# Factorisation loop of a convolution and NNMF block: filler matmuls and a clamp removed, shifts, residuals and low parts dealt to other engines

**Trace summary.** The page is one execution under the profiler, slowest core; times in us unless marked ns, Lnnn a source line. Parts: engine busy times, 40 slices in busy tenths (PEclk is TensorE's granted clock), DMA queues, the critical chain, the costliest instruction groups (busy, mean ns, idle before and its releaser), DMA issues. The chain is left out here.

```text
span 1084.2 us, 26571 instructions; the slowest of 8 cores (1053.1 to 1084.2 us)
## 1 busy us (share of the span) xinstructions
PE 975.8 (90%) x10396; PEld 695.5 (64%) x10396; DVE 852.9 (79%) x1424; ACT 446.9 (41%) x678; POOL 378.5 (35%) x388
## 2 busy tenths in 40 slices
PE   2799898899799999999899989999999999898897
PEld 1344343344587878777787877777777788777433
DVE  7775678887688888888888887688888788687577
ACT  1563443322344444444444443444444344342273
POOL 6644333411023333333333332233333233332056
PEclk9899899999899999999999998899999899899899
DMA  3222010121344445544444444344444344344401
GB/s 54 24 59 66 8 51 8 45 48 49 98 114 121 133 136 142 139 135 137 138 138 137 137 129 115 100 127 128 133 125 130 105 134 133 100 129 116 99 15 44
DMA packets 125755, 107.95 MB, mean 100 GB/s; under 512 B 38425, under 2 KB 121657, under 8 KB 125634
## 3 DMA queue, kind: packets, MB, share of 16 engines
q1 hardware_dynamic: 77730, 61.80, 23.4%
q10 hardware_dynamic: 47904, 44.46, 12.7%
HBM read 7.48 MB, written 6.60 MB: 13 GB/s over the span
## 5 line engine op out<-in xcount | busy, mean ns | idle before, releaser
L309 POOL TENSOR_TENSOR nn_hs<-lo_hf,nn_hs 128x512 f16<-128x512 f32 x96 | 126.1, 1314 | 442.1 <-ACT nn_hs L339 442.1
L501 PE MATMUL nn_P<-nn_hs,fw_w 128*64 128x256 f16 x1728 | 235.1, 274 | 33.9 <-DMA nn_hk<-nn_hs 21.2
L502 PE MATMUL nn_P<-nn_hk,fw_w 128*64 128x288 f16 x1728 | 253.9, 291 | 0.0
L520 PE MATMUL nn_P<-nn_nk,ho_stage 128*64 128x256 f16 x1800 | 235.9, 276 | 13.0 <-issue 10.4
L521 PE MATMUL nn_P<-nn_ns,ho_stage 128*64 128x256 f16 x1800 | 238.5, 277 | 0.0
L520 PEld LDWEIGHTS nn_P<-nn_nk,ho_stage 128*64 128x64 f16 x1800 | 187.2, 111 | 44.8 <-issue 37.8
L501 PEld LDWEIGHTS nn_P<-nn_hs,fw_w 128*64 128x64 f16 x1728 | 170.3, 109 | 67.8 <-issue 60.0
L326 ACT ACTIVATE nn_yy<-nn_yw 128x612 f32<-128x612 f32 x150 | 106.5, 710 | 246.4 <-DVE nn_yw L380 239.2
L521 PEld LDWEIGHTS nn_P<-nn_ns,ho_stage 128*64 128x64 f16 x1800 | 186.9, 110 | 0.0
L502 PEld LDWEIGHTS nn_P<-nn_hk,fw_w 128*64 128x64 f16 x1728 | 172.2, 110 | 0.9
L339 ACT ACTIVATE nn_hs<-lo_hf 128x512 f16<-128x512 f32 x144 | 90.8, 631 | 158.7 <-DVE lo_hf L433 124.0
(11 more groups left out here) (243 smaller groups left out, 1429.5 us busy)
## 6 DMA issues: line engine op xcount, KB each, us to landing
nn_nk<-nn_ns ACTq DMA_DIRECT2D x300, 76.5 KB, 2.4
nn_nk<-nn_ns SPq DMA_DIRECT2D x300, 72.2 KB, 2.0
nn_hk<-nn_hs SPq DMA_DIRECT2D x288, 72.0 KB, 2.1
nn_hk<-nn_hs ACTq DMA_DIRECT2D x288, 68.0 KB, 2.3
at_x<-in_x SPq DMA_DIRECT2D x4, 384.0 KB, 4.2
x_scratch<-ho_x SPq DMA_DIRECT2D x8, 192.0 KB, 2.4
lo_xt<-x_scratch SPq DMA_DIRECT2D x16, 96.0 KB, 2.0
h_scratch<-lo_hf SPq DMA_DIRECT2D x6, 256.0 KB, 3.0
```

Of the source, the lines that this page charges most:

```text
L309: e.tensor_tensor(hs[lane(i)][:, part(p, 1), 0:A_COLS], hf[lane(i)][:, unit(p), :], hs[lane(i)][:, part(p, 0), 0:A_COLS], ALU.subtract).th ...
L501: e.matmul(out[LOWER, 1:BC, rows_of(a)], w1[:, wp, a, g, LOWER], straight, start=new, stop=False, skip_group_check=True)
L502: mm = e.matmul(out[UPPER, :, rows_of(a)], w1[:, wp, a, g, UPPER], skewed, start=new, stop=False, skip_group_check=True)
L520: e.matmul(out[LOWER, :], w2[:, wp, a, g, LOWER], blocks(nk)[:, 0:AC, rows_of(a)], start=new, stop=False, skip_group_check=True)
```

**Starting point.**

| what | before |
| --- | --- |
| time, median of 3 runs | 1073.8 us (1069.25 to 1078.02) |
| span of the profiled execution, slowest core (core 7) | 1084.2 us |
| spans of its other cores | 1053.1 to 1066.8 us |
| busy share of that span, PE / DVE / ACT / POOL | 90% / 79% / 41% / 35% |
| mean granted TensorE clock of core 7 | 0.964 |

**Reference program.**

```python
def nnmf_conv(x, w):
    wp = jnp.abs(w)
    wp = wp / jnp.maximum(wp.sum(axis=(1, 2, 3), keepdims=True), EPS)
    wt = transpose_kernel(wp, HEADS)
    x = x / jnp.maximum(x.sum(axis=1, keepdims=True), EPS)
    cout = wp.shape[0]
    h = jnp.full((x.shape[0], cout, x.shape[2], x.shape[3]), 1.0 / cout, x.dtype)

    def step(h, _):
        recon = conv2d(h, wt, HEADS)
        nu = x / jnp.maximum(recon, EPS)
        h = h * conv2d(nu, wp, HEADS)
        h = h / jnp.maximum(h.sum(axis=1, keepdims=True), EPS)
        return (h, None)
    h, _ = lax.scan(step, h, None, length=ITERS)   # ITERS = 25
    return h
...
x_norm = layernorm_cf(x, g1, b1)
x = x + nnmf_conv(jnp.maximum(x_norm, EPS), Wc)
```

**Modification.** All of it is in the factorisation.

- TensorE: all filler matmuls go. The correlation of unit 1 (low part) of the iteration before comes ahead of the reconstruction of unit 0, and `sum_sofar` comes ahead of the reconstruction of unit 2.
- The clamp of the sums, an instruction of its own ahead of the reciprocal, becomes a minimum in the widening behind it; the reciprocal reads the sums from PSUM.
- GpSimd computes the residuals of units 1 and 2 and the low part of unit 1; VectorE keeps the residual of unit 0 and takes the low parts of units 0 and 2. Before, VectorE had all three residuals and the low part of unit 1, GpSimd the low parts of units 0 and 2. The partial sums on GpSimd are at other places of its list.
- Of the 24 shift DMAs, SyncE's queue issues 15 and ScalarE's 9, in another order; before it was 12 and 12.
- ScalarE waits for the clearing of the edges before its list. `nu_back` becomes one semaphore per unit.

```diff
@@ -203,17 +203,18 @@
         acc = [sb(f"acc{c}", [128, A_COLS]) for c in range(LANES)]
         POS_TILES, PIXELS = A_COLS // 128, PX * PY
         sx = sb("sx", [128, A_COLS])
-        sc, si = (sb(n, [128, POS_TILES * PIXELS]) for n in ("sc", "si"))
+        si = sb("si", [128, POS_TILES * PIXELS])
         P1 = [ctx.enter_context(nc.psum_tensor(f"nn_P1{i}", [128, 2, 512], F32)) for i in (0, 1)]
         P2 = ctx.enter_context(nc.psum_tensor("nn_P2", [128, 2, 512], F32))
         PS = ctx.enter_context(nc.psum_tensor("nn_PS", [128, 2, 512], F32))
         SUMS, SPREAD = PS[:, 0, 0:POS_TILES * PIXELS], PS[:, 1, 0:A_COLS]
 
         cleared, go = map(sem, ("cleared", "go"))
-        recon, weighed, logged, nu_hi, nu_back, nu_lo = map(sem, ("recon", "weighed", "logged", "nu_hi", "nu_back", "nu_lo"))
+        recon, weighed, logged, nu_hi, nu_lo = map(sem, ("recon", "weighed", "logged", "nu_hi", "nu_lo"))
+        nu_back = [sem(f"nu_back{p}") for p in range(UNITS3)]
         ratio, h_raw, h_norm, h_hi = map(sem, ("ratio", "h_raw", "h_norm", "h_hi"))
         h_lo = [sem(f"h_lo{p}") for p in range(UNITS3)]
-        summed, total, s_clamp, s_inv, s_spread = map(sem, ("summed", "total", "s_clamp", "s_inv", "s_spread"))
+        summed, total, s_inv, s_spread = map(sem, ("summed", "total", "s_inv", "s_spread"))
         s_wide = sem("s_wide")
         part_copied = [[[sem(f"copied{d}{c}{p}") for p in range(UNITS3)] if (d, c) != (0, 0) else ho.first_copied for c in range(LANES)] for d in (0, 1)]
         block = ctx.enter_context(nc.Block())
@@ -227,8 +228,6 @@
         last = lambda i: i >= SLOTS - LANES
         unit = lambda p: slice(2 * p, 2 * p + 2)
         part = lambda p, d: slice(4 * p + 2 * d, 4 * p + 2 * d + 2)
-        both = lambda t, c, q, p: t[c][(LOWER, UPPER)[q], 4 * p:4 * p + 4, :].rearrange("p g n -> p (g n)")
-
         half = lambda t, c, q, p, d: t[c][(LOWER, UPPER)[q], part(p, d), :].rearrange("p g n -> p (g n)")
 
         def at(b, lag):
@@ -267,6 +266,7 @@
                 shift = (BLOCK_B, 0)[q]
                 e.dma_start(half(nk, lane(i), q, p, d)[:, 0:2 * B_COLS - shift], half(ns, lane(i), q, p, d)[:, shift:]).then_inc(part_copied[d][lane(i)][p], 16)
 
+
             @only
             def skew_h_part(e, i, p, d, q):
                 if not last(i):
@@ -277,10 +277,12 @@
             sp.wait_ge(cleared, 3 * LANES + 2)
 
             def step(b):
-                skew_h_part(sp, at(b, 2), 1, 1, 0); skew_nu_part(sp, at(b, 1), 2, 1, 0); skew_h_part(sp, at(b, 2), 2, 0, 0)
-                skew_h_part(sp, at(b, 2), 2, 1, 0); load_x2(sp, b); skew_nu_part(sp, at(b, 0), 0, 0, 0); skew_nu_part(sp, at(b, 0), 1, 0, 0)
-                skew_nu_part(sp, at(b, 0), 0, 1, 0); skew_nu_part(sp, at(b, 0), 2, 0, 0); skew_h_part(sp, at(b, 1), 0, 0, 0)
-                skew_nu_part(sp, at(b, 0), 1, 1, 0); skew_h_part(sp, at(b, 1), 0, 1, 0); skew_h_part(sp, at(b, 1), 1, 0, 0)
+                skew_h_part(sp, at(b, 2), 0, 0, 0); skew_h_part(sp, at(b, 2), 0, 0, 1); skew_h_part(sp, at(b, 2), 0, 1, 1)
+                skew_h_part(sp, at(b, 2), 1, 0, 1); skew_h_part(sp, at(b, 2), 1, 1, 0); skew_nu_part(sp, at(b, 1), 2, 1, 1)
+                skew_h_part(sp, at(b, 2), 2, 0, 1); skew_h_part(sp, at(b, 2), 2, 1, 1); load_x2(sp, b)
+                skew_nu_part(sp, at(b, 0), 0, 0, 1); skew_nu_part(sp, at(b, 0), 0, 0, 0); skew_nu_part(sp, at(b, 0), 0, 1, 0)
+                skew_nu_part(sp, at(b, 0), 0, 1, 1); skew_nu_part(sp, at(b, 0), 1, 1, 1); skew_nu_part(sp, at(b, 0), 2, 0, 1)
+                skew_nu_part(sp, at(b, 0), 1, 1, 0)
             for b in range(SLOTS + DEPTH):
                 step(b)
             for c in range(LANES):
@@ -294,6 +296,20 @@
         def _(pool):
 
             @only
+            def residual(e, i, p):
+                y = yw[lane(i)][p][:, :, :]
+                need(e, nu_hi, 3 * i + p + 1)
+                e.tensor_tensor(y, y, ns[lane(i)][:, part(p, 0), :], ALU.mult).then_inc(nu_back[p], 1)
+
+
+            @only
+            def low(e, i, p):
+                if not last(i):
+                    need(e, h_hi, 3 * i + p + 1)
+                    e.tensor_tensor(hs[lane(i)][:, part(p, 1), 0:A_COLS], hf[lane(i)][:, unit(p), :], hs[lane(i)][:, part(p, 0), 0:A_COLS], ALU.subtract).then_inc(h_lo[p], 1)
+
+
+            @only
             def add(e, i, g):
                 need(e, h_raw, 3 * i + g // 2 + 1)
                 if g > 1:
@@ -301,24 +317,16 @@
                 a, h = acc[lane(i)], hf[lane(i)]
                 e.tensor_tensor(a[:, :], (a[:, :] if g > 1 else h[:, 0, :]), h[:, g, :], ALU.add).then_inc(summed, 1)
 
-
-            @only
-            def low(e, i, p):
-                if not last(i):
-                    need(e, h_hi, 3 * i + p + 1)
-                    e.tensor_tensor(hs[lane(i)][:, part(p, 1), 0:A_COLS], hf[lane(i)][:, unit(p), :], hs[lane(i)][:, part(p, 0), 0:A_COLS], ALU.subtract).then_inc(h_lo[p], 1)
-
-
             def step(b):
-                low(pool, at(b, 2), 2); add(pool, at(b, 1), 1); add(pool, at(b, 1), 2); add(pool, at(b, 1), 3)
-                low(pool, at(b, 1), 0)
+                add(pool, at(b, 1), 3); residual(pool, at(b, 0), 1); residual(pool, at(b, 0), 2); low(pool, at(b, 1), 1)
+                add(pool, at(b, 0), 1); add(pool, at(b, 0), 2)
             for b in range(SLOTS + DEPTH):
                 step(b)
 
         @block.scalar
         def _(act):
             act.preload_act_table_set("natural_log_exp_and_others")
-
+            act.wait_ge(cleared, 3 * LANES + 2)
 
             @only
             def logarithm(e, i, p):
@@ -344,6 +352,7 @@
                 need(e, (nu_hi, nu_lo)[d], 3 * i + p + 1)
                 shift = (BLOCK_B, 0)[q]
                 e.dma_start(half(nk, lane(i), q, p, d)[:, 0:2 * B_COLS - shift], half(ns, lane(i), q, p, d)[:, shift:]).then_inc(part_copied[d][lane(i)][p], 16)
+
 
             @only
             def skew_h_part(e, i, p, d, q):
@@ -351,14 +360,13 @@
                     need(e, (h_hi, h_lo[p])[d], (3 * i + p + 1, i + 1)[d])
                     shift = (0, BLOCK_A)[q]
                     e.dma_start(half(hk, lane(i), q, p, d)[:, shift:], half(hs, lane(i), q, p, d)[:, 0:2 * SKEW_A - shift]).then_inc(part_copied[d][lane(i)][p], 16)
+
             def step(b):
-                skew_h_part(act, at(b, 2), 1, 0, 1); split(act, at(b, 2), 2); skew_h_part(act, at(b, 2), 1, 1, 1)
-                skew_nu_part(act, at(b, 1), 2, 1, 1); skew_h_part(act, at(b, 2), 2, 0, 1); skew_h_part(act, at(b, 2), 2, 1, 1)
-                logarithm(act, at(b, 0), 0); nu_high(act, at(b, 0), 0); logarithm(act, at(b, 0), 1)
-                skew_nu_part(act, at(b, 0), 0, 0, 1); nu_high(act, at(b, 0), 1); skew_nu_part(act, at(b, 0), 1, 0, 1)
-                skew_nu_part(act, at(b, 0), 0, 1, 1); logarithm(act, at(b, 0), 2); nu_high(act, at(b, 0), 2)
-                skew_nu_part(act, at(b, 0), 2, 0, 1); split(act, at(b, 1), 0); skew_h_part(act, at(b, 1), 0, 0, 1)
-                skew_nu_part(act, at(b, 0), 1, 1, 1); split(act, at(b, 1), 1); skew_h_part(act, at(b, 1), 0, 1, 1)
+                skew_h_part(act, at(b, 2), 1, 0, 0); skew_h_part(act, at(b, 2), 0, 1, 0); split(act, at(b, 2), 2); skew_h_part(act, at(b, 2), 1, 1, 1)
+                skew_nu_part(act, at(b, 1), 2, 1, 0); skew_h_part(act, at(b, 2), 2, 0, 0); skew_h_part(act, at(b, 2), 2, 1, 0); logarithm(act, at(b, 0), 0)
+                nu_high(act, at(b, 0), 0); logarithm(act, at(b, 0), 1); nu_high(act, at(b, 0), 1); skew_nu_part(act, at(b, 0), 1, 0, 0)
+                skew_nu_part(act, at(b, 0), 1, 0, 1); logarithm(act, at(b, 0), 2); nu_high(act, at(b, 0), 2); skew_nu_part(act, at(b, 0), 2, 0, 0)
+                split(act, at(b, 1), 0); split(act, at(b, 1), 1)
             for b in range(SLOTS + DEPTH):
                 step(b)
 
@@ -384,12 +392,12 @@
             def residual(e, i, p):
                 y = yw[lane(i)][p][:, :, :]
                 need(e, nu_hi, 3 * i + p + 1)
-                e.tensor_tensor(y, y, ns[lane(i)][:, part(p, 0), :], ALU.mult).then_inc(nu_back, 1)
+                e.tensor_tensor(y, y, ns[lane(i)][:, part(p, 0), :], ALU.mult).then_inc(nu_back[p], 1)
 
 
             @only
             def nu_low(e, i, p):
-                need(e, nu_back, 3 * i + p + 1)
+                need(e, nu_back[p], i + 1)
                 e.scalar_tensor_tensor(ns[lane(i)][:, part(p, 1), :], yw[lane(i)][p][:, :, :], 1.0, ns[lane(i)][:, part(p, 0), :],
                                        ALU.subtract, ALU.mult, reverse0=True).then_inc(nu_lo, 1)
 
@@ -404,23 +412,19 @@
                 else:
                     e.tensor_tensor(h, fresh, h, ALU.mult).then_inc(h_raw, 1)
 
-            @only
-            def clamp_sum(e, i):
+
+            @only
+            def invert_sum(e, i):
                 need(e, total, i + 1)
-                e.tensor_scalar(sc[:, :], SUMS, S_LOW, None, ALU.max).then_inc(s_clamp, 1)
-
-
-            @only
-            def invert_sum(e, i):
```

(52 more changed lines are left out.)

**Predicted.** It took TensorE as setting the pace; 0.21 + 0.4 + 0.1 = 0.71 us times 50 steps gave 35 us at most, counted as 28: 1073.8 - 28 = 1046 us, between 1020 and 1078, with 0.70 for faster.

**After the run.** Slower: a run takes 1.8% more time than it did.

The changed kernel takes 1093.4 us (median, 1092.2 to 1100.4) against 1073.2 us before, a ratio of 1.018 (95% interval 1.013 to 1.023): 20 us slower, where 28 us faster were forecast. All ratios are of undisturbed executions, against the kernel before on the same chip; the traced execution of one kernel, the one before without its three fillers, was a slow one, so only its steps at full clock are used. The profiled execution's slowest core has a span of 1091.0 us, the others 1077.3 to 1090.4 us, and the mean granted clock of a die went from 0.976 and 0.972 to 0.955 on both.

The account below looks back on a forecast made before the run.

Parts of the forecast that it names:

- the 18 ahead of the spreading: TensorE behind the matmuls of the sums: these fillers fill a wait; removing them leaves idle time and gains nothing by itself.
- its strongest way to the other side: TensorE in the factorisation: without fillers its clock falls more often, adding 41 us, to 1087 us; slower had chance 0.16.
- a gain of 28 us: Factorisation, 50 steps: 35 us at most, counted as 28 us for steps in which another wait takes its place.
- the price of one such stretch: TensorE's clock from 840 to 850 us: granted 0.66, so 3.4 us lost; assumed in every fourth step for the slower case.
- the engine that sets the pace: Factorisation steps: TensorE, busy for 90% of the span against 79% for VectorE.
- The term of 0.4 us for the three fillers: TensorE ahead of the last correlation: fillers hold the queue 0.50 us; removal saves 0.4 us a step, the shift having landed.
- the clamp's 0.21 us: VectorE's chain behind the matmuls of the sums: without the separate clamp it gets 0.21 us shorter per step.
- The 0.1 us for the new deal of shifts and arithmetic: Each step: residuals on GpSimd and the correlation ahead of the reconstruction that waits for its shifts save 0.1 us.
- GpSimd's share: GpSimd in each step: two residuals near 1.6 us each for one low part, 2 us more; busy only 35%.

**Why the prediction was wrong.**

**The fillers were what the time hung on.** The main cause of the 20 us is that the filler matmuls were taken out. Taken out of the kernel before and nothing else, they cost 1.0% (0.5 to 1.5); put back into the changed kernel and nothing else, they bring it from 1.018 to 1.003 (1.000 to 1.006) of the time before. The prediction said that the 18 ahead of the spreading only fill a wait, so that taking them away "leaves idle time and gains nothing by itself". That the idle time would cost something it named as a rival and left out of its sum.

The fillers also kept TensorE's clock at 2.4 GHz: without any, the part of the factorisation at half clock went from 11.7 to 75.7 us in the old order of work and from 10.7 to 52.4 us in the new one. TensorE's pauses in the changed kernel are short, 1.1 us from the last matmul of the sums to the first of the spreading and 1.2 us ahead of the last correlation. The prediction named the clock as its strongest way to the other side, at 1087 us, and gave slower a chance of only 0.16. That its 1087 us lies near the measured 1093 us is partly luck: it added 41 us for the clock to a gain of 28 us that did not come. Measured, the half-clock time rose by 40.7 us, which at half speed is at most 20 us. It had a row for the price of one such stretch but took its rarity in the old trace, which was made with the fillers in place, as if it held without them. It also took TensorE as the engine that sets the pace, since it was busy for 90% of the span. Part of that was the fillers: in the changed kernel TensorE is busy for 82%, and the kernel is slower.

**The term of 0.4 us for the three fillers was nothing.** Three matmuls stood in TensorE's queue for 0.5 us ahead of the correlation of unit 2, and the prediction let the correlation start that much earlier. Taken out alone of the kernel before they gave 1.004 (0.999 to 1.009), where 0.4 us a step would give 0.981. Under them lay another wait: the correlation overwrites a PSUM bank (TensorE's result memory) that VectorE's `update` of unit 0 still reads. The rows of the kernel before show it, VectorE's `update` and then the first matmul of the correlation:

```profile
612.93 0.68 DVE L405 TENSOR_TENSOR lo_hf<-nn_P,lo_hf 128x512 f32<-128x512 f32 x1
...
613.76 0.27 PE L520 MATMUL nn_P<-nn_nk,ho_stage 128*64 128x256 f16 x1
```

The `update` ends at 613.61 and the correlation starts 0.15 us later; over eight cores that distance is 0.15 us in the median both with the three fillers and without them, and the start stays 4.28 us behind the reciprocal. The prediction asked only for the shift, about which it was right (it had landed 3.6 us behind the reciprocal), and not for the second semaphore in `corr_mm`, `h_raw`. This was its largest term, 20 of 35 us.

**Of the clamp's 0.21 us little was left, and nothing while the fillers stood.** The prediction let the chain from the sums to the spreading get shorter by the time from the clamp's start to the reciprocal's. The reciprocal does come 0.21 us earlier. But the widening behind it became longer; before and after (ns min/median/max):

```profile
L423 DVE COPY nn_sx<-nn_si x50: 293/294/296, 305.9 to 1005.4; 128x256 f32<-128x256 f32 x50
```

```profile
L426 DVE TENSOR_SCALAR nn_sx<-nn_si x50: 293/429/449, 304.8 to 1012.4; 128x256 f32<-128x256 f32 x50
```

The minimum that it now holds is not the reason, since the same instruction took 293 to 296 ns throughout in the changed kernel with the old lists of VectorE and GpSimd. The reason is GpSimd at work beside it: over the eight cores of the changed kernel the widening took 0.29 us in the 103 cases with no GpSimd instruction running and 0.43 us in the median of the 297 with one. From the last matmul of the sums to the first of the spreading it is 1.31 us in the kernel before, 1.18 without its fillers, 1.09 in the changed kernel and 0.98 there with the old lists of VectorE and GpSimd (means of full-clock steps). So the clamp is worth 0.20 us with the old lists and 0.09 us with the new ones. In the changed kernel with its fillers back it is 1.30 us, as before: the 18 fillers take about 1.1 us by themselves, so that they would have to be fewer for the shorter chain to show.

**The 0.1 us for the new deal of shifts and arithmetic had the wrong sign.** The prediction counted this much a step for the other work dealt to other engines and the correlation put ahead. With the fillers back the changed kernel is 0.3% slower, not faster, although VectorE has less to do. `update` of unit 0 now ends early (3.7 us behind the reciprocal instead of 4.1), and in its place the last correlation waits for its shift: one half of it stands in SyncE's list behind a shift of unit 1, and both halves had landed 4.2 us behind the reciprocal instead of 3.6 us. Without fillers TensorE sits idle for 1.2 us ahead of this correlation. But this wait isn't the lever that it looks: when that shift was put one place forward its wait fell from 34.7 to 9.3 us over 500 us of trace, and the time stayed (ratio 1.0155), as the shifts behind it in the list came later; when two shifts went to ScalarE's queue, the time rose to 1.027. Nor can the lists be mixed: the new kernel with the old shift lists took 1.034, with the old VectorE and GpSimd lists 1.073. TensorE's new order of calls was in all of these; by itself it was not tried.

**GpSimd's share was judged by its idle time alone.** Its residual took 1.564 us, as estimated (1.6 us). What was left out is what it does beside VectorE: GpSimd's running sum went from 0.727 to 0.909 us, and the low part on VectorE took 0.993 us in the mean where it had been 0.68 us, with a median of 0.681 and a longest of 1.684 us. With the old lists of both engines in the changed kernel the sums took 0.734 us and the low part on VectorE 0.685 us in the mean (0.692 at most), so it is the new lists that bring the longer ones. The Trainium skill has it in "GPSIMD Engine Reference", section "Key points", that the two engines share their SBUF interfaces and contend when VectorE has two inputs in SBUF. A low part has two such inputs, and the trace agrees in part: the 288 low parts that ran while GpSimd ended its own low part and began a sum took 1.49 us in the mean, the 480 others, all beside some GpSimd instruction too, 0.68 us. What this costs the step is not shown, since with the old lists another wait grew and the kernel took 1.073.

**What stays open.** That the fillers are worth the time is shown; by what path is not. The clock is part of it. In the old order of work 9.3 of the 14.2 us that the factorisation grew without them lie in steps touched by a half-clock stretch. In the new order it is 2.7 of 13.5 us: the other 10.8 us are in steps at full clock, which took 14.04 us without fillers and 13.82 us with them (49 steps). With the 18 alone back, the half-clock time fell from 52.4 to 11.1 us but the factorisation only from 698.9 to 693.9 us, and the ratio stayed at 1.016 (1.008 to 1.023); with the three as well it was 685.4 us at the same clock. With the three there already, the 18 brought 43.1 down to 10.7 us of half clock and 703.6 down to 685.4 us, but 14.7 of these 18.2 us are in full-clock steps too (14.12 against 13.82 us). So the three fillers are worth some 8 us in the new order that no clock record explains, while without the 18 or in the old order they are worth nothing certain. Between the kernels with and without the three the distance between matmuls ahead of the reconstruction of unit 1 differs most of the reconstructions' (0.17 against 0.37 us in the mean). Why pauses filled with matmuls shorten steps that are at full clock anyway was not found.

**What to carry to other kernels.**

A trace made with filler matmuls cannot tell how often the clock falls without them; before counting their removal as free, take them out of the old kernel alone, which here would have shown 1.0% at once. Where a filler sits in front of a wait, list every semaphore of the instruction behind it and find the one that ends last under the filler: here it was not the transfer but another engine still reading the bank. In a ring of engines that all wait for each other's small transfers, the longest wait in the profile is not what one of them is worth: cutting it from 34.7 to 9.3 us left the time where it was.

**What the runs showed that was not expected.**

Half-clock stretches came with pauses of about 1 us in a step of 14 us: when the fillers left the old kernel, the idle share of TensorE between the first and the last reciprocal went from 4.8% to 15.1% and the share at half clock from 1.7% to 10.9%. In the changed kernel with the 18 fillers ahead of the spreading the share at half clock was 1.6% with TensorE idle for 11.2% of the time; with only the three ahead of the correlation it was 6.1% at 15.5% idle.

A half-clock stretch took less from the step than the slower matmuls would suggest: without fillers the factorisation of the old kernel had 64 us more of it and grew by only 14.2 us. Part of that is that the spreading no longer stands behind 18 fillers and comes 0.13 us earlier in each step (1.18 against 1.31 us behind the sums).

How long one VectorE instruction takes depended on what GpSimd did beside it: the same 128x256 widening took 0.29 or 0.43 us, the same 128x512 low part 0.68 or up to 1.69 us.
